# Loads of x issued in pairs ahead of the odd stores, and a narrower inverse standard deviation, in a two-layer convolution kernel

## The diff under test

It does two things. In `image` of SyncE, both loads of x of a pair of chunks are issued before the store of the odd chunk, where the store stood between them. In the statistics, the group means and variances are kept once per group (8 columns) and not once per channel (16), and the own group's value of each partition, which was the 17th column of the same power, gets a variance, a power and two semaphores of its own; the votes of the two channels of a group are added before they are multiplied by the inverse standard deviation.

```diff
...
 B, C, H, W = 16, 16, 512, 512
+GROUPS = 8
 E = 3
...
 SETUP_LINKS = 3
-IMAGE_LINKS = 23
+IMAGE_LINKS = 25
...
-        cst = sb("cst", [P, 5 * P + TAPS + 3 * C])
+        cst = sb("cst", [P, 5 * P + TAPS + 2 * C])
         avg_group, ones, ident, avg_four, repeat = (cst[:, i * P:(i + 1) * P] for i in range(5))
         centre = cst[:, 5 * P:5 * P + TAPS]
-        place_of = cst[:, 5 * P + TAPS:].rearrange("p (k c) -> p k c", k=3)
+        place_of = cst[:, 5 * P + TAPS:]
         fcw = sb("fcw", [P, E, C])
...
         ones_row = sb("ones_row", [1, P])
-        minus_half = sb("minus_half", [P, C + 1])
+        minus_half = sb("minus_half", [P, B])
         half_power = sb("half_power", [P, B])
...
         st_early, st_late, st = (sb(name, [P, 2]) for name in ("st_early", "st_late", "st"))
-        spread = sb("spread", [P, 3, C])
-        gs = sb("gs", [P, 3 * (C + 1)])
-        group_mean, group_square = gs[:, 0:C + 1], gs[:, C + 1:2 * (C + 1)]
-        channel_mean = gs[:, 2 * (C + 1):2 * (C + 1) + C]
-        own_mean = gs[:, C:C + 1]
-        mean_square = sb("mean_square", [P, C + 1])
-        var = sb("var", [P, C + 1])
-        rstd = sb("rstd", [P, C + 1])
-        own_rstd = rstd[:, C:C + 1]
+
+        spread = sb("spread", [P, 2 * C])
+        gs = sb("gs", [P, 2 * C + 2])
+        group_mean, channel_mean, group_square = gs[:, 0:GROUPS], gs[:, GROUPS:GROUPS + C], gs[:, GROUPS + C:2 * C]
+        own_mean, own_square = gs[:, 2 * C:2 * C + 1], gs[:, 2 * C + 1:2 * C + 2]
+        mean_square = sb("mean_square", [P, GROUPS])
+        var = sb("var", [P, GROUPS])
+        rstd = sb("rstd", [P, GROUPS])
+        own_mean_square = sb("own_mean_square", [P, 1])
+        own_var = sb("own_var", [P, 1])
+        own_rstd = sb("own_rstd", [P, 1])
         off_mean = sb("off_mean", [P, C])
         votes = sb("votes", [P, E, C])
-        ballots = sb("ballots", [P, E, C + 1])
+        group_votes = sb("group_votes", [P, E, GROUPS])
+        ballots = sb("ballots", [P, E, GROUPS + 1])
         logit = sb("logit", [P, E])
...
         small_odd, small_even = acc[:, 2 * CW - W:2 * CW], acc[:, CW - W:CW]
-        means_at = small_odd[:, 0:3 * (C + 1)]
+        means_at = small_odd[:, 0:2 * C + 2]
         ysums_at = small_even[0:T, 64:67]
...
         rstd_ready = sem("rstd_ready")
+        own_var_ready = sem("own_var_ready")
+        own_rstd_ready = sem("own_rstd_ready")
         logit_top = sem("logit_top")
...
                                 sp.dma_start(xs[:, c, 0:CW], mid_chunks[c]).then_inc(first_in, 16)
-                            if c % 2 == 0:
-                                store(b, d, 1)
+                        store(b, d, 1)
...
                     pool.wait_ge(var_ready, b + 1)
-                    nc.gpsimd.tensor_tensor(rstd[:], var[:], minus_half[:], ALU.pow).then_inc(rstd_ready, 1)
+                    nc.gpsimd.tensor_tensor(rstd[:], var[:], minus_half[:, 0:GROUPS], ALU.pow).then_inc(rstd_ready, 1)
+                    pool.wait_ge(own_var_ready, b + 1)
+                    nc.gpsimd.tensor_tensor(own_rstd[:], own_var[:], minus_half[:, 0:1], ALU.pow).then_inc(own_rstd_ready, 1)
...
                 pool.wait_ge(var_ready, B + 1)
-                nc.gpsimd.tensor_tensor(rstd1[:], var1[:], minus_half[:, 0:B], ALU.pow).then_inc(rstd_ready, 1)
+                nc.gpsimd.tensor_tensor(rstd1[:], var1[:], minus_half[:], ALU.pow).then_inc(rstd_ready, 1)
...
                     pe.wait_ge(stats_ready, b + 1)
-                    nc.tensor.matmul(means_at.rearrange("p (k c) -> p k c", k=3)[:, :, 0:C], ones, spread[:], start=True, stop=True)
-                    nc.tensor.matmul(means_at[:, C:2 * (C + 1):C + 1], avg_group, st[:], start=True, stop=True).then_inc(groups_ready, 1)
+                    nc.tensor.matmul(means_at[:, 0:2 * C], ones, spread[:], start=True, stop=True)
+                    nc.tensor.matmul(means_at[:, 2 * C:2 * C + 2], avg_group, st[:], start=True, stop=True).then_inc(groups_ready, 1)
...
                                                         op0=ALU.mult, op1=ALU.add), base)
-                    nc.vector.tensor_scalar(spread[:, 0:3:2, :], place_of[:, 0:3:2, :], st[:, 0:1], None, ALU.mult)
-                    nc.vector.tensor_scalar(spread[:, 1, :], place_of[:, 1, :], st[:, 1:2], None, ALU.mult).then_inc(stats_ready, 1)
+                    nc.vector.tensor_scalar(spread[:, 0:GROUPS + C], place_of[:, 0:GROUPS + C], st[:, 0:1], None, ALU.mult)
+                    nc.vector.tensor_scalar(spread[:, GROUPS + C:], place_of[:, GROUPS + C:], st[:, 1:2], None, ALU.mult).then_inc(stats_ready, 1)
...
                     dve.wait_ge(groups_ready, b + 1)
-                    link(nc.vector.tensor_copy(gs[:, 0:3 * (C + 1) - 1], means_at[:, 0:3 * (C + 1) - 1]), base)
+                    link(nc.vector.tensor_copy(gs[:], means_at), base)
                     link(nc.vector.tensor_tensor(mean_square[:], group_mean, group_mean, ALU.mult), base)
...
                                                    op0=ALU.add, op1=ALU.subtract).then_inc(var_ready, 1)
-                    link(nc.vector.tensor_tensor(off_mean[:], channel_mean, gs[:, 0:C], ALU.subtract), base)
+                    link(nc.vector.tensor_tensor(own_mean_square[:], own_mean, own_mean, ALU.mult), base)
+                    nc.vector.scalar_tensor_tensor(out=own_var[:], in0=own_square, scalar=EPS, in1=own_mean_square[:],
+                                                   op0=ALU.add, op1=ALU.subtract).then_inc(own_var_ready, 1)
+                    link(nc.vector.tensor_tensor(off_mean[:].rearrange("p (g c) -> p g c", c=2),
+                                                 channel_mean.rearrange("p (g c) -> p g c", c=2),
+                                                 group_mean[:, :, None].to_broadcast([P, GROUPS, 2]), ALU.subtract), base)
                     link(nc.vector.tensor_tensor(votes[:], fcw[:], off_mean[:, None, :].to_broadcast([P, E, C]), ALU.mult), base)
+                    link(nc.vector.tensor_reduce(out=group_votes[:], in_=votes[:].rearrange("p e (g c) -> p e g c", c=2), axis=AX,
+                                                 op=ALU.add), base)
...
                     dve.wait_ge(rstd_ready, b + 1)
-                    link(nc.vector.tensor_tensor(ballots[:, :, 0:C], votes[:], rstd[:, None, 0:C].to_broadcast([P, E, C]), ALU.mult), base)
+                    link(nc.vector.tensor_tensor(ballots[:, :, 0:GROUPS], group_votes[:], rstd[:, None, :].to_broadcast([P, E, GROUPS]),
+                                                 ALU.mult), base)
                     link(nc.vector.tensor_reduce(out=logit[:], in_=ballots[:], axis=AX, op=ALU.add), base)
...
                     link(nc.vector.reciprocal(inv_sum[:], esum[:]), base)
-                    link(nc.vector.tensor_scalar(route[:], expo[:], inv_sum[:], own_rstd, ALU.mult, ALU.mult), base)
+                    dve.wait_ge(own_rstd_ready, b + 1)
+                    link(nc.vector.tensor_scalar(route[:], expo[:], inv_sum[:], own_rstd[:], ALU.mult, ALU.mult), base)
                     if isinstance(b, int) and b == 0:
...
                 dve.wait_ge(consts_in, 16 * 4)
-                link(nc.vector.tensor_copy(ballots[:, :, C], fcb), 0)
+                link(nc.vector.tensor_copy(ballots[:, :, GROUPS], fcb), 0)
                 link(nc.vector.tensor_copy(w8[:], w_ints), 0)
...
     quarter_of_sums = f32(0.25)
-    consts = np.zeros((P, 5 * P + TAPS + 3 * C), f32)
+    consts = np.zeros((P, 5 * P + TAPS + 2 * C), f32)
     consts[:, 0:P] = same_group * quarter_of_sums / f32(16)
...
     consts[:, 5 * P:5 * P + TAPS] = _first_conv(identity)
-    in_group = (channel[:, None] // 2 == np.arange(C)[None, :] // 2) * quarter_of_sums / f32(16)
+    in_group = (channel[:, None] // 2 == np.arange(GROUPS)[None, :]) * quarter_of_sums / f32(16)
     in_channel = (channel[:, None] == np.arange(C)[None, :]) * quarter_of_sums / f32(8)
-    consts[:, 5 * P + TAPS:] = np.concatenate([in_group, in_group, in_channel], axis=1)
+    consts[:, 5 * P + TAPS:] = np.concatenate([in_group, in_channel, in_group], axis=1)
...
```

## The program it belongs to

```python
# x is (16, 16, 512, 512) float32
def _gn(v, G=8, eps=1e-5):                 # group norm: eight groups of two channels, per image
    g = v.reshape(B_, G, C_ // G, H_, W_)
    m = jnp.mean(g, axis=(2, 3, 4), keepdims=True)
    s = jnp.var(g, axis=(2, 3, 4), keepdims=True)
    return ((g - m) / jnp.sqrt(s + eps)).reshape(v.shape)

# layer 0, on v = _gn(x): a 3x3 convolution whose weights are mixed per image from three experts
pooled = v.mean(axis=(2, 3))
routing = softmax(pooled @ fc_w.T + fc_b, axis=1)
kernels = einsum('bn,noihw->boihw', routing, w_experts)
x = x + conv3x3(reflect_pad(v), kernels) + bias

# layer 1, on v = _gn(x): a 3x3 convolution of values rounded to 8 bits, with one scale for the whole batch
scale_input = max(abs(v)) / 128
x_q = round(clip(v / scale_input, -127, 127))
x = x + conv3x3(zero_pad(x_q), weight_int8) * (scale_input * scale_weight) + bias
```

## Baseline

| | before |
|---|---|
| median of 3 runs | 3384.44 us (3383.95 to 3384.6) |
| the profiled execution, its own time | 3393.2 us |
| its span | 3391.4 us |
| PE, DVE, ACT, POOL busy, of the span | 85%, 75%, 47%, 4% |
| first stage (0 to 1990 us): PE busy, DVE busy, granted clock, DMA share | 1719.84 us, 1317.97 us, 0.97, 0.87 |
| second stage (1990 to 3391 us): the same | 1171.03 us, 1241.52 us, 0.95, 0.95 |
| one image in the first stage (424.4 to 545.6 us): PE busy, clock, DMA share | 110.69 us of 121.20, 0.99, 0.88 |

### One profiled run, no edit

The page is one execution under the profiler, slowest core; times in us unless marked ns, Lnnn a source line. Parts: engine busy times, 40 slices in busy tenths (PEclk is TensorE's granted clock), DMA queues, the critical chain, the costliest instruction groups (busy, mean ns, idle before and its releaser), DMA issues.

```text
span 3391.4 us, 109986 instructions
## 1 busy us (share of the span) xinstructions
PE 2890.9 (85%) x46406; PEld 1086.8 (32%) x46406; DVE 2559.5 (75%) x2775; ACT 1580.6 (47%) x1057; POOL 134.0 (4%) x438
## 2 busy tenths in 40 slices
PE   2888898898898898989989868888888888888887
PEld 1333333333333333333333323332222222222222
DVE  7676666666666766776676359998888888888888
ACT  1555555554565555555555554443333333333332
POOL 1000000000000000000000000000000000000000
PEclk9999999999999999999999989999999999999999
DMA  7888888898898898888988858999999999999998
GB/s 303 280 285 259 289 281 268 282 307 265 270 320 264 277 310 271 286 284 286 299 287 282 265 197 341 426 417 384 383 377 382 381 381 386 381 380 380 383 383 335
DMA packets 194910, 1086.55 MB, mean 320 GB/s; under 512 B 29264, under 2 KB 29264, under 8 KB 96208
## 3 DMA queue, kind: packets, MB, share of 16 engines
q1 hardware_dynamic: 194512, 1080.78, 89.5%
HBM read 543.79 MB, written 536.87 MB: 319 GB/s over the span
## 4 chain that ended last, share of the span: by engine, by line
issue 51%; DMA 19%; PE 13%; DVE 9%; POOL 3%; ACT 3%; SPq 1%; DVEq 0%; POOLq 0%; ACTq 0%
DMA xs<-mid 18%; PE acc L572 5%; DVE xs L812 4%; PE acc L476 3%; DVE y L797 3%; ACT y L424 3%; PE acc L458 2%; POOL rstd L322 1%; PE acc L587 1%; PE acc L577 1%; POOL diff L317 1%; DMA xs<-in_x 1%; DVE bn L615 1%; SPq L285 1%; DVE xs L799 0%
## 5 line engine op out<-in xcount | busy, mean ns | idle before, releaser
L615 DVE BATCH_NORM_STATS2 bn<-xs 128x6 f32<-128x512 f32 x1024 | 631.2, 681 | 490.0 <-DMA xs<-in_x 488.5
L476 PE MATMUL acc<-xs,w 32*32 32x512 f32 x24480 | 918.3, 601 | 74.1 <-PE acc L476 50.9
L424 ACT ACTIVATE y<-xs,q_bias,q_scale 128x2048 f32 x256 | 536.0, 2094 | 847.1 <-DMA xs<-mid 730.4
L572 PE MATMUL acc<-xs,w 128*128 128x512 bf16 x3072 | 764.8, 401 | 153.5 <-DVE xs L812 144.4
L388 ACT ACTIVATE y<-acc,y_bias 128x2048 f32<-128x2048 f32 x256 | 503.5, 1967 | 731.7 <-PE acc L476 452.2
L458 PE MATMUL acc<-xs,w 64*32 64x512 f32 x12192 | 791.8, 618 | 44.1 <-issue 43.5
L812 DVE SCALAR_TENSOR_TENSOR xs<-acc,out_scale,xs 128x1024 f32 (+1 forms) x512 | 642.2, 1279 | 67.3 <-PE acc L587 65.1
L689 DVE TENSOR_REDUCE maxs<-squared 128x2048 f32 (+1 forms) x256 | 581.6, 2272 | 81.3 <-ACT squared L393 75.2
L476 PEld LDWEIGHTS acc<-xs,w 32*32 32x32 f32 x24480 | 398.3, 103 | 576.0 <-issue 505.3
L393 ACT ACTIVATE squared<-y,minus_mean 128x2048 f32<-128x2048 f32 x256 | 512.7, 2003 | 32.2 <-ACT y L388 5.8
L572 PEld LDWEIGHTS acc<-xs,w 128*128 128x128 bf16 x3072 | 290.9, 102 | 623.7 <-issue 325.8
(11 more groups left out here) (91 smaller groups left out, 433.5 us busy)
## 6 DMA issues: line engine op xcount, KB each, us to landing
xs<-in_x SPq DMA_DIRECT2D x256, 1028.0 KB, 7.5
xs<-mid SPq DMA_DIRECT2D x256, 1024.0 KB, 14.4
out<-xs SPq DMA_DIRECT2D x256, 1024.0 KB, 12.4
mid<-y SPq DMA_DIRECT2D x256, 512.0 KB, 7.2
mid<-y SPq DMA_DIRECT2D x256, 256.0 KB
mid<-y SPq DMA_DIRECT2D x512, 128.0 KB
ends_x<-in_ends SPq DMA_DIRECT2D x16, 257.0 KB, 7.5
squared<-in_w_int SPq DMA_DIRECT2D x1, 864.0 KB, 4.7
```

Source lines behind the costliest of these rows:

```text
L424: nc.scalar.activation(y[:, u % 2, :], xs[:, j * RING + u, 0:CW], ACT.Identity, scale=q_scale[:, bass.ds(b, 1)], bias=q_bias[:, bass.ds(b, ...
L476: made = nc.tensor.matmul(acc[quadrant(2 - 2 * (q // 2) + (h ^ t % 2)), at:at + W], w32[quadrant(r), odd, (3 + dx) * T:(4 + dx) * T], rows ...
L572: nc.tensor.matmul(acc[:, at(a)], w8[:, tap:tap + P], far(a)[:, dx:dx + W], start=(dx == 0), stop=(dx == 2))
L615: last = nc.vector.bn_stats(bn[:, odd, i * G + a, :], rows[:, a, 1:W + 1])
```

## On the chip

New time over old: 0.9879, so faster.

| | before | after |
|---|---|---|
| median | 3384.52 us (3383.95 to 3391.7) | 3345.19 us (3336.75 to 3353.67) |
| ratio, 95% interval | | 0.9879 (0.9849 to 0.9909) |
| span of the profiled execution | 3391.4 us | 3335.0 us |
| first stage, to the power that ends it | 1994.6 us | 1954.7 us |
| second stage, the rest | 1396.8 us | 1380.3 us |

The kernel became 39 us faster. The boundary of the stages is the start of the last power on GpSimd, over the batch; the first stage is 39.9 us shorter, and the second, whose code is unchanged, 16.5 us in these two executions (more on that at the end).

What follows compares the result with a forecast made beforehand. TensorE was taken to set the first stage's pace, the second stage unchanged. Wait, clock and power terms summed to 49 to 72 us less, 54 us kept for busy queues: 3330 us predicted, range 3298 to 3368 us.

Steps and rivals of the forecast that it cites:

- the load of the last chunk: First stage, turn of images: second load issued about 7 us earlier, nearly all TensorE's wait for statistics goes, 36 to 52 us.
- The step that missed: GpSimd's power, 3.06 us for 17 columns, about 1.5 us for 8; mostly hidden behind TensorE's convolution, gain 5 to 12 us.
- The second power and the added VectorE steps: In the statistics: they were to fit in the time in which VectorE waited for the first power.
- The clock: The 48 matmuls behind the idle: part of 2.3 us back, about 0.5 us a turn, or 8 us.
- The strongest way to the other side: Odd stores behind two 1 MB loads land late; 0.3 us on 128 pairs eats 38 us, 0.7 gives 3420; slower 0.06.
- The sum: All terms together: 49 to 72 us less, of which 54 us kept because queues are already 87% busy.

## Afterwards

### Why the prediction was right, and which of its terms were not

**The main cause: the load of the last chunk comes in time.** At each turn of images TensorE stood still in the middle of chunk 14 for a small matmul over the next image's statistics. The chunk that completes them was loaded 7.7 us after its partner: the odd store stood in between, which waited 1.5 us for ScalarE's evacuation and then had six transfers to issue. With both loads first, TensorE's wait for these statistics fell from 31.7 us to 2.6 us. With the new order of loads and stores and the old statistics the kernel took 3354.62 us where the kernel before took 3394.58 us on the same chip, and 3367.24 where it took 3395.66 us on another: 40 and 28 us less. The new order in only the one pair of eight that loads this chunk took 3374.91 us, against the same 3394.58 us (20 us by the medians; 30 us by the ratio of 0.9911, between 16 and 44 us); in the seven other pairs it took 3392.72 us (ratio 0.9981, not told apart from before). So the late load is the main cause, and without it the rest of the order is worth nothing that was seen; but this one pair alone does not give all that the order gives, and what the other pairs add to it is not explained.

The prediction said that the second load of the pair would go out some 7 us earlier, that the statistics would then be held by VectorE's own order, and that nearly all of the wait would go. These words hold as far as rows show them; how much sooner the load landed, they do not show, as the statistics no longer wait for it. Its size for it, 36 to 52 us, was too large: the wait itself fell by 29 us, and part of that came back one step later. With the order alone TensorE's wait for the next image's mixed weights grew from 20.8 to 30.5 us.

**The step that missed: the power was taken as mostly hidden, at 5 to 12 us.** The power is the inverse standard deviation on GpSimd, which the change cut from 17 columns to 8. With the old order it is hidden: with the new statistics and the loads and stores as before the kernel took 3387.64 us against 3394.58 us, which cannot be told from no change. But the prediction took the price from the old schedule. Once the statistics come in time, the chain from the variance to the mixed weights is the next that TensorE waits for, and the power of 3.06 us stands in it. Side by side on one chip, with the order alone TensorE stood for the weights 25.5 us over the turns, with the whole change 5.7 us, and the kernel took 3367.24 and 3338.71 us, 28.5 us apart. How much of this is firm: the intervals of the two ratios do not meet (0.9827, 0.9787 to 0.9867, and 0.9915, 0.9886 to 0.9944), but the first stages of the two profiles differ by only 12.8 us. The power's 1.65 us for 8 columns was foreseen at 1.5 us. The second power and the added VectorE steps showed no cost: VectorE had waited 2.13 us for the first power, and waits 0.21 us now in the turn read.

**The clock: 8 us were counted for matmuls that would run faster behind a shorter idle; in sum nothing came.** TensorE's busy time in the first stage was 1720.44 us before and 1726.13 us after. In the turn read, before, the 48 even matmuls behind the idle of 3.93 us took 5.09 us instead of 2.83, and the granted clock of that stretch was 0.55, so for the most part the lower of its two levels, 1.2 of 2.4 GHz. After, the 48 at this place took 2.81 us, but behind an idle of 1.55 us at the small matmul for the weights, 96 odd matmuls took 4.80 us at a granted clock of 0.64, where before they had taken 3.40 us at 1.00:

```profile
431.44 3.40 PE L476 MATMUL acc<-xs,w 32*32 32x512 f32 x96
```

```profile
414.41 4.80 PE L483 MATMUL acc<-xs,w 32*32 32x512 f32 x96
```

In this turn the slow stretch moved to other matmuls. Over the whole kernel the even matmuls of the first stage got 27.3 us cheaper (791.8 to 764.5 us) and the odd ones 32.2 us dearer (918.3 to 950.5 us), and the granted clock of the middle of the stage went only from 0.97 to 0.98.

The Trainium skill, in "Perfetto Trace Analysis", section "Per-engine timelines", says that the profiler estimates when a matmul ends rather than observing it. So the two busy times are read here only against each other, with the same number of matmuls in both (46,406 in the whole kernel, 37,186 of them in the first stage).

**The strongest way to the other side did not happen.** It was that the odd stores, behind 2 MB of loads, would reach memory too late for the next odd evacuation. ScalarE's waits for stores were 6.5 us in 4 times before and 10.3 us in 3 times after, from 60 to 1820 us, where 38 us and more had been feared. The even stores even landed sooner: a median of 5.8 us from issue where it was 7.2 us. It is the order that does this, as the median was 5.8 to 6.0 us in every kernel with the new order in seven or eight pairs, and 6.9 to 7.2 us in the others. An even store is now issued behind an odd one, where it used to be issued right behind a load of 1 MB; that this is the reason is likely and was not tried.

On this the Trainium skill, in "DMA: Bandwidth & Descriptors", section "Two DMAs through the same engine are not ordered", says that the descriptors of one queue of one DMA engine start in order. The medians of the even stores fit this, but no row here shows the order inside one engine. The late load of before is another matter: SyncE itself issued it late, at 410.51 us instead of some 403 us.

**The sum** was 54 us of gain. 39 us were measured first (ratio 0.9879), and 57 us by the medians on another chip (0.9827). That it came out near is in part luck: the load and the clock together had been counted at 44 to 60 us, and the order of the transfers gave 28 and 40 us, while the power, counted at 5 to 12 us, gave more than that by the medians of the two kernels measured side by side.

### What to carry to other kernels

SyncE issued its transfers in the order of its program here, so a store that waited for ScalarE and then had six transfers to issue held back the load behind it by 7.7 us. Put the load that a critical chain waits for ahead, and look for the one pair without which the rest gives nothing. Read what a shorter step is worth in the schedule that the rest of the change makes, not in the old one: here the same halved power was worth 7 us with the old order, which could not be told from nothing, and 28.5 us by the medians with the new one. After a wait is gone, look for where it went: with the new order alone the next wait of the chain grew by 10 us. And the idle that went did not give back TensorE's clock in this kernel.

### What the runs showed of the hardware that was not expected

The second stage, whose code never changed, took 1396.8 us in the profile before and 1380.3 us after; in the six other profiles it took 1399.4, 1397.6, 1396.4, 1395.0, 1394.4 and 1387.6 us. The stretches of 100 us show how (us, busy time and instructions of PE, PEld, DVE, ACT and POOL, granted clock, DMA share, GB/s), first of the kernel before and then of the kernel after:

```profile
2100.00:2200.00 100.00, 88.73 (x737) 31.61 (x734) 97.79 (x83) 41.27 (x21) 0.00 (x0) 1.00 1.01 423
...
2300.00:2400.00 100.00, 85.83 (x657) 30.05 (x654) 87.55 (x74) 37.70 (x18) 0.00 (x0) 0.93 0.98 381
2400.00:2500.00 100.00, 84.11 (x662) 29.46 (x660) 88.08 (x73) 37.69 (x18) 0.00 (x0) 0.95 0.98 384
```

```profile
2100.00:2200.00 100.00, 88.50 (x739) 31.57 (x740) 97.90 (x82) 41.70 (x21) 0.00 (x0) 1.00 1.01 426
...
2300.00:2400.00 100.00, 83.66 (x697) 29.99 (x690) 93.61 (x78) 40.35 (x20) 0.00 (x0) 1.00 1.01 403
2400.00:2500.00 100.00, 83.38 (x687) 29.96 (x686) 92.91 (x77) 40.80 (x20) 0.00 (x0) 1.00 1.01 406
2500.00:2600.00 100.00, 83.23 (x651) 29.32 (x650) 87.77 (x74) 38.24 (x19) 0.00 (x0) 0.95 0.97 379
```

After its first 100 us or so, in which it moves less (234 GB/s before), the stage runs at 403 to 426 GB/s and at some point falls to about 380 GB/s for the rest, together with the granted clock: near 2300 us before, near 2500 us after. What makes it fall, and when, was not tried. It may be part of why single executions of the kernel after lie up to 17 us apart, but only one of them was profiled. As the second stage of one and the same code took 1380.3 to 1399.4 us in the eight profiles, the 16.5 us are not credited to the change.

The power on GpSimd cost 3.06 us for 17 columns, 1.65 us for 8 and 0.55 us for 1 in the turn read, by an estimate from these three about 0.16 us a column above a start of some 0.4 us; an ordinary subtraction of 8 columns took 0.20 us there.
